# A graph-attention kernel: chunk groups of 4, 4, 4, 2 in place of 4, 4, 2, 4

### Which function is being tuned?

```python
h = layer_norm(x, ln1_w)
xl = (h @ lin_l_w.T + lin_l_b).reshape(n, 8, 16)
xr = (h @ lin_r_w.T + lin_r_b).reshape(n, 8, 16)
e = (edge_attr @ lin_edge_w.T).reshape(-1, 8, 16)
z = leaky_relu(xl[src] + xr[dst] + e, 0.2)
logits = einsum('ehc,hc->eh', z, att)
num = exp(logits - segment_max(logits, dst)[dst])
alpha = num / segment_sum(num, dst)[dst]
attn_out = segment_sum(xl[src] * alpha[..., None], dst).reshape(n, d) + attn_bias
x1 = x + attn_out
y = x1 + relu(layer_norm(x1, ln2_w) @ fc_w.T) @ proj_w.T
out = layernorm(x + y)
```

### Which lines change?

The item's last six chunks are cut as 4 and 2, no longer as 2 and 4. Group 2 is now chunks 8 to 11 and group 3 chunks 12 and 13. The number of chunks, of groups, of matmuls and of elements stays; so do both places in each engine's order at which the groups stand, `SUMMED` (VectorE adds `gx` in groups 2 and 3) and `HALVES` (the reduction takes chunks 0 to 7, then 8 to 13). The last item has 9 chunks, in groups of 4, 4 and 1, before and after.

```diff
 CW = CH + CH % 2
-GROUPS = [(0, 4), (4, 4), (8, 2), (10, 4)]
+GROUPS = [(0, 4), (4, 4), (8, 4), (12, 2)]
 SUMMED = (2, 3)
 HALVES = [(0, 8), (8, CH - 8)]
```

### What does the profiler show before the change?

One profiled execution on the slowest core, in us unless ns is written; L12 is line 12 of the kernel. 1 busy time (PEld: TensorE's weight loads), 2 busy tenths in 40 slices (PEclk: granted clock), 3 DMA queues, 4 the chain that ended last, 5 costly groups with the idle time before them and its releaser, 6 DMA issues.

```text
span 2079.2 us, 64900 instructions
## 1 busy us (share of the span) xinstructions
PE 1902.6 (92%) x20434; PEld 1819.4 (88%) x20434; DVE 1896.7 (91%) x5698; ACT 1538.9 (74%) x3796; POOL 1490.6 (72%) x1578
## 2 busy tenths in 40 slices
PE   7589999999999999999999999999999999999996
PEld 6588899899889998989899889898999999899896
DVE  8589999999999999999999999999999999999995
ACT  4467777777777777777777777777777777777774
POOL 1477777777777777777777777777777777777770
PEclk9799999999999999999999999999999999999997
DMA  6533343433444444444444444444444443333430
GB/s 196 170 115 109 117 122 121 121 122 121 121 122 121 122 121 121 121 122 121 121 121 121 121 122 120 121 121 122 121 122 121 119 121 119 119 116 120 120 115 15
DMA packets 155973, 250.60 MB, mean 121 GB/s; under 512 B 51696, under 2 KB 116336, under 8 KB 155936
## 3 DMA queue, kind: packets, MB, share of 16 engines
q1 hardware_dynamic: 105920, 147.62, 23.1%
q0 software_dynamic: 50016, 102.53, 17.0%
HBM read 236.18 MB, written 13.83 MB: 120 GB/s over the span
## 4 chain that ended last, share of the span: by engine, by line
POOL 70%; issue 24%; DVE 2%; PE 1%; DMA 1%; POOLq 0%; ACT 0%; SPq 0%; DVEq 0%; ACTq 0%
POOL gx L459 70%; DMA px<-x_in 1%; PE pag L554 1%; DVE pf L842 0%; DVE pst L857 0%; DMA xl_tab<-pf 0%; DVE pmv L853 0%; POOLq L315 0%; POOLq L455 0%; PE pz L507 0%; DMA gx<-xl_tab,edg 0%; POOLq L469 0%; SPq L350 0%; PE pag L629 0%; PE pnd L571 0%
## 5 line engine op out<-in xcount | busy, mean ns | idle before, releaser
L459 POOL DMA_INDIRECT gx<-xl_tab,edg x1563 | 1482.9, 949 | 540.3 <-issue 540.3
L531 PE MATMUL pz<-w_e,ea 128*128 128x128 f32 x3126 | 560.1, 285 | 35.3 <-DMA gx<-xl_tab,edg 32.7
L531 PEld LDWEIGHTS pz<-w_e,ea 128*128 128x128 f32 x3126 | 443.8, 194 | 55.3 <-issue 52.5
L736 ACT ACTIVATE m<-m 128x1792 f32<-128x1792 bf16 x112 | 399.2, 3564 | 0.0
L681 ACT ACTIVATE zr<-pz 128x512 f32<-128x512 f32 (+1 forms) x447 | 241.1, 539 | 207.3 <-DVE pz L877 113.0
L554 PE MATMUL pag<-msg,m 128*128 128x136 f32 x3126 | 386.5, 282 | 1.6 <-DVE msg L1057 1.6
L554 PEld LDWEIGHTS pag<-msg,m 128*128 128x128 f32 x3126 | 374.7, 192 | 1.8 <-DVE msg L1057 1.8
L533 PE MATMUL pz<-gx,ident 128*128 128x128 f32 x1792 | 348.7, 277 | 0.0
L540 PE MATMUL pz<-xrw,mt 128*128 128x128 bf16 x4689 | 336.3, 220 | 0.0
L883 DVE SCALAR_TENSOR_TENSOR zl<-pz,zr 128x512 f32<-128x512 f32 (+1 forms) x447 | 274.6, 614 | 57.5 <-ACT zr L681 57.2
L540 PEld LDWEIGHTS pz<-xrw,mt 128*128 128x128 bf16 x4689 | 301.6, 98 | 5.4
(11 more groups left out here) (150 smaller groups left out, 2970.5 us busy)
## 6 DMA issues: line engine op xcount, KB each, us to landing
ea<-ea_t_in SPq DMA_DIRECT2D x112, 896.0 KB
gx<-xl_tab,edg POOLq DMA_INDIRECT x1563
xq<-x_in SPq DMA_DIRECT2D x112, 64.0 KB
xw<-x_in SPq DMA_DIRECT2D x112, 64.0 KB
out_rows<-ob SPq DMA_DIRECT2D x112, 64.0 KB
px<-x_in SPq DMA_DIRECT2D x33, 192.0 KB, 2.6
xl_tab<-pf SPq DMA_DIRECT2D x33, 192.0 KB, 2.2
drow<-dst_row_in SPq DMA_DIRECT2D x112, 56.0 KB
```

The costliest lines, as they stand in the source:

```text
L459: pool.indirect_dma_start(out=gx[:, j, c, :], out_offset=None, in_=xl_tab, in_offset=bass.IndirectOffsetOnAxis(ap=edg[:, j, 0, c:c + 1], a ...
L531: pe.matmul(pz[:, q % 2, k], ea[:, (j - 1) % 2, (c0 + k) * P:(c0 + k + 1) * P], w_e[:], start=k == 0, stop=False)
L736: nc.scalar.activation(m32[:, (j - 1) % UN], m16[:, (j - 1) % UN].rearrange("p n c -> p c n")[:, 0:CH], ACT.Copy).then_inc(a_m32, 1)
```

### What were the times without the change?

| | |
|---|---|
| median time | 2080.03 us |
| profiled execution: time, span | 2080.92 us, 2079.2 us |
| busy share of the span | PE 92%, VectorE 91%, ScalarE 74%, GpSimd 72% |
| chain that ended last, by engine | POOL 70%, issue 24%, DVE 2% |
| granted TensorE clock, 200 to 1900 us | 1.00 of full speed |
| DMA, mean over the span | 121 GB/s |
| gathers (L459), 1000 to 1100 us | 81, 946 ns each, and 24.7 us idle between them |
| one item in that stretch | VectorE starts the same instruction every 17.55 us |

### What was predicted before the run?

Gathers set the pace, with the other engines' ring hardly faster: 0.64 + 0.2 - 0.2 = 0.64 us, less 0.25 us hidden, leaves about 0.4 us an item, 44 us over 111 items. Forecast 2123 us, between 2095 and 2145.

### Did it help?

The kernel now needs 5.0% more time.

The kernel with groups of 4, 4, 4, 2 takes 2185.76 us (median of four, 2181.98 to 2187.10) against 2080.70 us before, timed beside it: 1.0505 times as long, 95% interval 1.0489 to 1.0521. It lost 105 us, where 42 were forecast.

What follows compares the result with a forecast made beforehand.

Steps and rivals of the forecast that it cites:

- The pace of before: Steady part before the change: 14 gathers at 946 ns plus 0.30 us idle each set 17.5 us an item.
- 0.25 us of slack: Other engines' ring against the gathers: TensorE's gather wait, 0.27 us an item, hides 0.25 us of the ring's growth.
- Group 2 comes later: TensorE's group 2 takes 1.56 us against 0.92, so VectorE's add comes 0.64 us later; its relu wait grows 0.2 us.
- VectorE's wait for xrw: Given back on VectorE: of 0.29 us an item, about 0.2 us goes, covered by the longer leaky relu.
- The ring that closes: From VectorE's last logits over TensorE, VectorE's group 2 add and ScalarE's relu to the next logits: grows 0.64 us.
- TensorE's longer wait for hn: ScalarE's relu and one-hots come over a microsecond later; the wait before the logits' transpose takes TensorE's longer wait up.
- The shorter group 3 wins nothing: Group 3 with two chunks: no gain, since its relu already ended well before VectorE wanted it.
- The rival that the ring has slack for all of it: Ring slack exceeds 0.27 us (VectorE idles 1.0 us an item), gathers stay the pace, 2080 us; within 0.2%: chance 0.09.

### Why was the prediction wrong?

The main cause of the 105 us: with four chunks in group 2, TensorE reaches the end of each item 1.24 us before hn is there (the normalised rows of an older item, from ScalarE), and nearly as long before ms (the item's maxima, from VectorE). Behind this idle time its clock falls to half in four items of ten. Filling the idle time with four useless matmuls took the ratio to the kernel before from 1.0505 to 1.0159. So some 72 us (3.46% of 2080.7) are the clock, and some 33 us are the longer ring at full clock. The means of an item say the same: 18.47 us after, 17.84 us with the idle time filled, 17.51 us before, which over 111 items is 70 and 37 us.

Step by step:

- **The pace of before.** That the gathers set 17.5 us an item, with the other engines close behind, was right. The prediction took 0.25 us of slack, which is how much the other engines' ring (a chain of waits that comes back to its start one item later) was shorter than the gathers' pace; it read this from TensorE's wait for a gather alone. With one gather in 14 taken away the kernel fell from 2085.51 to 2039.38 us and an item to 17.11 us: the slack was 0.40 us.
- **Group 2 comes later.** 0.64 us was forecast for TensorE; in the trace after, group 2 takes 1.62 us against 0.92. VectorE's idle time before its add rose from 0.25 to 0.94 us an item, and that before the leaky relu from 0.45 to 0.66 us, where 0.2 us was forecast. Right, and well sized. Of VectorE's wait for xrw, 0.29 us an item, 0.2 us was to go; all of it went.
- **The ring that closes.** The prediction had it run from VectorE's logits to TensorE. That is the longest ring of before. After the change it isn't: the weight load's wait for the logits falls from 59.0 to 5.3 us. The ring now closes sooner, from the relu of group 2 to TensorE by two arms side by side: ScalarE's one-hot copy and normalisation to hn, and VectorE's leaky relu and maxima to ms. Taking hn alone off it turned 1.24 us of waiting for hn into 1.08 us for ms and left 2176.54 us; taking both off gave 2088.68 us, 0.5% above the kernel before. The longest ring grew by 0.73 us (17.11 to 17.84 us), not 0.64, and of that 0.40 was hidden, not 0.25. That 0.33 us an item is left, near the 0.4 forecast, is luck: it is another ring, and the two misses cancel. An estimate of the 0.73 us from the rows: on the way to hn TensorE's group 2 takes 0.70 us more, VectorE's add 0.26 us (0.69 against 0.43) and ScalarE's relu 0.21 us (0.59 against 0.38), 1.17 us together; 0.42 us of this first used up the time for which TensorE had waited for the logits on the same way, which leaves 0.75 us, if there was no other slack on it.
- **TensorE's longer wait for hn, the step that failed.** The prediction saw it ("TensorE waits longer for hn, but it has the wait before the logits' transpose to take that up") and put it at nothing. The wait before the logits could take up 0.42 us an item; the wait for hn grew by 0.86 us, from 0.38 to 1.24 us. So it was neither taken up nor without a price: it put TensorE's idle time into one piece. The matmuls behind it ran, in one such item, at a granted clock of 0.57 on average over 3.16 us, most of them at half rate, 0.43 us a pair against 0.22. Such an item takes 19.3 us against 17.85, since nothing in the ring has slack left to cover 1.5 us. The Trainium skill, "TensorE: Matmul & The Clock Gate", "HAM oscillation — how this bites in real kernels", describes a matmul kernel that loses its clock again at each wait between bursts of matmuls. The trace here agrees in part: the clock fell in four items of ten, behind a wait shorter than those of that example, and for another engine's chain where the example waits for DMA. DMA traffic as the cause is excluded: a group 0 at full clock had a DMA share of 0.90 beside it, the slow one 0.72.
- **The shorter group 3 wins nothing.** Right: the work that TensorE has less there comes back as idle time before hn.

The rival that the ring has slack for all of it was wrong: 0.40 us of slack stood against 0.73 us of growth.

### What carries over to other kernels?

When engines run hand-ordered loops with under half a microsecond of slack, follow a later result down every way on which it comes back, and take the longest; take one arm off alone, and the next one holds the time. Look at where a change leaves TensorE idle, and in what length of piece, even when that idle time is off the sum: 1.24 us in one piece here cost twice what the longer chain did. A granted clock below that of before, over a window of the steady part (0.96 against 1.00 here, which the digits of the page don't show), beside an unchanged instruction count is the sign, and cheap filler matmuls in the gap are the test. When an instruction is moved into a wait, look whether a new wait right behind takes the gain back: here 0.32 us of work filled the wait for the relu, and 0.36 us of waiting for xrw came in its place.

### What was not expected of the hardware?

With 1.24 us of idle time in each item at the same place, only 38 of 92 items ran slow, in no strict order (19.2, 17.8, 17.9, 19.3, 17.8, 19.6 us one after another), and the clock came back within the same item. Why these items and not the others stays open. With 0.29 us left at that place, or with waits of 0.70 and 0.31 us at two other places in an item, no item was slow. The Trainium skill, "TensorE: Matmul & The Clock Gate", "What's actually happening", names two states of the clock that one will see, 1.2 and 2.4 GHz. The trace agrees: pairs follow every 0.43 us at the lower level and every 0.22 us at the upper.

GpSimd's busy time grew where one would look for idle time. In the kernel with one gather in 14 taken away, GpSimd shows no wait for another engine beyond 0.3 us in all between 200 and 1900 us, and yet an item takes 17.11 us, where 13 gathers at 1.25 us are 16.2 us. Most of the rest lies in one gather of each item, which takes 1.61 us where the usual one takes 0.94 us. What it waits for wasn't looked into.
